# A vision tower's mixer layer on two PSUM banks, its last image by token halves, and new hand-written instruction lists

## The chip, the cores and the metric

One Trainium2 chip, one core of it. The metric is the device time of one execution in microseconds. The program runs on TensorE (PE), VectorE (DVE), ScalarE (ACT), GpSimd (POOL) and, for transfers, SyncE (SP).

## The reference

Eight images of 3 x 256 x 256 each pass a tower of three stages; rows of the image are the 256 tokens, its columns the 256 features.

```python
# tok: grey image, two 3x3 edge filters, sum of absolute values / 2
h = _L0_tok_ref(x, scharr)                     # (8, 256, 256)
# attn: quantised linear W_in -> xi, z (512 each); causal convolution of 4 taps, silu -> xs
#   dBC = bitlinear(xs, W_x); delta = softplus(bitlinear(dBC[:64], W_dt)); B, C: 16 states each
deltaA = exp(delta[..., None] * A)             # (256 tokens, 512 channels, 16 states)
BX = delta[..., None] * Bm[:, :, None, :] * xs[..., None]
hs = scan over the tokens: h = deltaA * h + BX
y = einsum('blen,bln->ble', hs, Cm) + D * xs
h = h + bitlinear(silu(z) * y, W_out)          # attn of layernorm(h)
# ffn of layernorm(h): rank 64, wide layer of 1024
h = h + (gelu((n @ U1) @ V1 + b1) @ U2) @ V2 + b2
```

## The kernel before

Channels (512 = 4 tiles of 128) lie on the partitions and tokens (256) along the free axis while the state space is computed. For each image and each of the 16 states `n` there are these steps, and they make up most of the time:

- `decay(i, n, half)` on ACT: dA = exp(delta * A), two activations of 255 columns into one of three PSUM banks of `dA`. It may run at most three halves ahead of the scan.
- `b_times_dx(i, n)`: BX = dx * B. For the states in `VECTOR_STATES` it runs on DVE, which reads the row of B from PSUM bank `Y`, where PE's `b_row` has put it, two states at a time; for the other ten states it runs on POOL, which reads B from `Bb`.
- `scan(i, n, half)` on DVE: two scans of 512 columns for a state, into a ring of four buffers `hs`.
- `c_times_h(i, n)` on POOL: hs = hs * C, with C from `Cb`.
- `add_state(i, n)` on PE: eight transposes that add the state to `y_ps` (two banks). Scan `n` waits until state `n - 4` has been added.

`dx_image(i)` (dx = xs * delta) on POOL begins an image's states. `Bb` and `Cb` are filled by transfers that SP issues (`b_rows`, `c_rows`) from a copy of B and C in memory, which `rows_out` writes from `bcT`.

Beside the states of image p run the first stage of image p+1 (grey, edges, convolution, x_silu, quantisation, dt, softplus, delta) on PSUM banks `Xa` and `Xb`, and what follows the states of image p-1 on bank `Y`: `gate`, `u_quant`, `wo_ps`, `h2_tiles`, `norm2`, `n2T`, `pT`, then the wide layer as `H_ps(i, a)` (two matmuls of 256 columns) and `gelu(i, a)` for a = 0 to 3, `q2_ps`, `out_ps`, `out_tile`, `store`. `Y` also holds the rows of B and the gate's `z_ps`.

Nothing is scheduled by a program: every engine has one list per stretch, written out by hand: `prologue()`, `phase(p)` for p = 0 to 6, and `epilogue()` for image 7. An engine does its list in that order, and each step first waits for the counters it needs. A wait thus holds back all that stands behind it on its engine. ACT must load another table of functions between the exp/ln group, silu and gelu; `preload_act_table_set` marks those places. The gelu stretch of ACT's `phase` before is:

```python
                act.preload_act_table_set("gelu_apprx_tanh_and_others")
                gelu(p - 1, 0)
                act.preload_act_table_set("natural_log_exp_and_others")
                dt_rstd(p + 1)
                decay(p, 11, 0)
                decay(p, 11, 1)
                act.preload_act_table_set("gelu_apprx_tanh_and_others")
                gelu(p - 1, 1)
                bcT_copy(p + 1)
                dtT_copy(p + 1)
                gelu(p - 1, 2)
                softplus_abs(p + 1, 0)
                gelu(p - 1, 3)
```

## Time and profile before

| | us |
|---|---|
| median of 3 runs | 664.45 (663.97 to 669.14) |
| the profiled execution | 664.39, span 662.6, mean granted clock 0.889 |
| start to `dx_image(0)` | 66.44 |
| `dx_image(0)` to `dx_image(1)` | 63.96 |
| `dx_image(1)` to `dx_image(7)` | 417.66, six periods of 67.75 to 70.59 |
| `dx_image(7)` to the last `add_state` | 74.7 |
| last `add_state` to the end | 39.8 |

`dx_image` runs once for each image (L335, eight times), and cuts the span into periods. The span is the time between the first and the last instruction; 1.8 us of the profiled execution lie outside it. A period of the middle is read as a pipeline in which four engines are each busy for 59 to 63 us of 70.

### The profile page before, as it was taken

How to read it: one execution, taken by the hardware profiler on the slowest of the kernel's cores; microseconds unless marked ns; L12 is line 12 of the kernel's file. 1: busy time of each engine (PE TensorE's matmuls, PEld its weight loads, DVE VectorE, ACT ScalarE, POOL GpSimd, SP SyncE). 2: the span in 40 equal slices, each digit the busy share in tenths (PEclk: the TensorE clock that was granted, in tenths of full speed). 3: DMA queues.
4: the chain of work that ended last, by engine and by line, in shares of the span. 5: the costliest groups of instructions: out<-in, count | busy, mean ns of one | idle time of the engine just before them, and what ended most of it. 6: DMA issues, size and time to landing. Idle time of an engine off the chain costs nothing. (4 is left out here: it accounts for less than half of the span.)

```text
span 662.6 us, 8488 instructions
## 1 busy us (share of the span) xinstructions
PE 523.8 (79%) x2820; PEld 409.2 (62%) x2820; DVE 497.5 (75%) x855; ACT 504.9 (76%) x1074; POOL 514.1 (78%) x242
## 2 busy tenths in 40 slices
PE   0876895699789878988988888997899786668656
PEld 0654774478557756776667766785678554645423
DVE  5523789699968996799689986999689968793510
ACT  4354579778987898879897998789878987567541
POOL 0600689997998799869996999789987999999500
PEclk9985997799899998899799988998999996676856
DMA  6303500150025002500232004100410014000000
GB/s 167 88 1 112 193 0 1 70 189 1 0 67 192 0 1 83 188 5 1 60 136 79 0 11 152 64 1 1 160 64 1 0 60 181 1 0 0 17 0 16
DMA packets 21854, 39.22 MB, mean 59 GB/s; under 512 B 5593, under 2 KB 15226, under 8 KB 21811
## 3 DMA queue, kind: packets, MB, share of 16 engines
q1 hardware_dynamic: 19859, 36.78, 16.1%
q10 hardware_dynamic: 1952, 1.90, 0.9%
q8 instruction: 22, 0.36, 0.2%
q14 instruction: 21, 0.17, 0.1%
HBM read 36.32 MB, written 2.36 MB: 58 GB/s over the span
## 5 line engine op out<-in xcount | busy, mean ns | idle before, releaser
L1193 DVE TENSOR_TENSOR_SCAN hs<-dA,BX 128x512 f32<-128x512 f32 x256 | 296.4, 1206 | 74.7 <-ACT dA L665 53.3
L358 POOL TENSOR_TENSOR hs<-hs,Cb 128x1024 f32<-128x1024 f32 x128 | 298.9, 2356 | 19.8 <-DVE hs L1193 19.5
L665 ACT ACTIVATE dA<-delta,A 128x255 f32<-128x255 f32 x512 | 214.8, 464 | 23.3 <-DVE hs L1193 21.2
L347 POOL TENSOR_TENSOR BX<-dx,Bb 128x1024 f32<-128x1024 f32 x80 | 187.6, 2358 | 34.1 <-DVE hs L1193 34.0
L1356 PE MATMUL y_ps<-eye_c,hs 128*128 128x128 f32 x1024 | 149.1, 299 | 17.2 <-POOL hs L358 17.0
L1356 PEld LDWEIGHTS y_ps<-eye_c,hs 128*128 128x128 f32 x1024 | 131.2, 156 | 36.8 <-POOL hs L358 23.3
L1177 DVE TENSOR_TENSOR BX<-dx,Y 128x1024 f32<-128x1024 f32 x48 | 58.0, 1214 | 5.1 <-issue 2.4
L1611 PE MATMUL Y<-PTs,V1s 65*128 65x256 f32 x128 | 45.2, 485 | 15.3 <-ACT Hs L640 10.6
L335 POOL TENSOR_TENSOR dx<-xs,delta 128x1024 f32<-128x1024 f32 x8 | 18.9, 2357 | 38.6 <-DVE delta L1113 38.6
L1611 PEld LDWEIGHTS Y<-PTs,V1s 65*128 65x128 f32 x128 | 26.1, 227 | 29.8 <-ACT Hs L640 19.8
L1401 PE MATMUL Xb<-ximg,grey_i 128*128 128x256 f32 x96 | 32.2, 505 | 5.5 <-DVE delta L1113 5.5
L1531 PE MATMUL Y<-bcT,eye_c 32*128 32x256 f32 x96 | 28.7, 420 | 6.6 <-DVE BX L1177 3.9
L640 ACT ACTIVATE Hs<-Y 128x512 f32<-128x512 f32 x32 | 19.1, 597 | 18.4 <-PE Y L1611 18.2
L1401 PEld LDWEIGHTS Xb<-ximg,grey_i 128*128 128x128 f32 x96 | 24.9, 264 | 11.6 <-issue 6.4
L1619 PE MATMUL Y<-Hs,U2s 128*64 128x256 f32 x128 | 31.5, 403 | 0.7 <-ACT Hs L640 0.7
L1465 PE MATMUL Xa<-xi,conv_i 128*128 128x256 f32 x128 | 29.8, 385 | 1.6 <-DVE xi L1031 1.2
L1465 PE MATMUL Xb<-xi,conv_i 128*128 128x256 f32 x128 | 29.0, 378 | 0.0
L1465 PEld LDWEIGHTS Xa<-xi,conv_i 128*128 128x128 f32 x128 | 23.6, 189 | 7.0 <-DVE xi L1031 4.0
L1542 PE MATMUL y_ps<-D_i,xs 128*128 128x128 f32 x128 | 18.1, 300 | 11.7 <-DVE u L1122 11.7
L1465 PEld LDWEIGHTS Xb<-xi,conv_i 128*128 128x128 f32 x128 | 24.2, 189 | 3.4
L1619 PEld LDWEIGHTS Y<-Hs,U2s 128*64 128x64 f32 x128 | 17.9, 145 | 13.6 <-ACT Hs L640 3.6
L1531 PEld LDWEIGHTS Y<-bcT,eye_c 32*128 32x128 f32 x96 | 16.9, 195 | 14.4 <-issue 12.7
(192 smaller groups left out, 829.1 us busy)
## 6 DMA issues: line engine op xcount, KB each, us to landing
Cb<-bc_dram SPq DMA_DIRECT2D x32, 512.0 KB, 4.8
ximg<-in_x_dram SPq DMA_DIRECT2D x16, 384.0 KB, 4.0
Bb<-bc_dram SPq DMA_DIRECT2D x8, 768.0 KB, 5.4
Bb<-bc_dram SPq DMA_DIRECT2D x8, 512.0 KB, 4.6
out_dram<-h SPq DMA_DIRECT2D x8, 256.0 KB, 2.3
Cb<-in_L_attn_W_in_dram ACTq DMA_DIRECT2D x1, 1024.0 KB, 6.6
BX<-in_L_attn_W_out_dram ACTq DMA_DIRECT2D x1, 512.0 KB, 10.6
xhalo<-in_x_dram SPq DMA_DIRECT2D x16, 6.0 KB
```

Of the source, the lines that this page charges most:

```text
L347: pool.tensor_tensor(BX[:, g % RING, :].rearrange("p (t w) -> p t w", t=ET), dx[:, i % 2, :, :], Bb[:, k, :].unsqueeze(1).to_broadcast([P, ...
L358: pool.tensor_tensor(part, part, Cb[:, n, :].unsqueeze(1).to_broadcast([P, ET, TOK]), ALU.mult).then_inc(S["hc_done"], 1)
L640: act.activation(Hs[:, 2 * a:2 * a + 2, :], Y[:, :].rearrange("p (t w) -> p t w", t=2), ACT.Gelu_apprx_tanh).then_inc(S["H"], 1)
L665: last = act.activation(dA[:, q % BANKS, e * TOK + 1:(e + 1) * TOK], delta[:, i % 2, et, 1:], ACT.Exp, scale=A[:, et, n:n + 1])
L1177: dve.tensor_tensor(BX[:, g % RING, :].rearrange("p (t w) -> p t w", t=ET), dx[:, i % 2, :, :], Y[:, k % 2 * TOK:(k % 2 + 1) * TOK].unsque ...
L1193: dve.tensor_tensor_scan(hs[:, g % RING, part], dA[:, q % BANKS, :], BX[:, g % RING, part], 0.0, ALU.mult, ALU.add).then_inc(S["scan"], 1)
L1356: return pe.matmul(dst, src, idn, start=start, stop=True, is_transpose=True, skip_group_check=True)
L1401: last = pe.matmul(Xb[:, r * DIM:(r + 1) * DIM], grey_i[:, c, :], ximg[:, i % 2, r, c, :], start=(c == 0), stop=(c == COLOURS - 1))
L1465: last = pe.matmul(dst, conv_i[:, et, j, :], xi[:, et, j:j + TOK], start=(j == 0), stop=(j == TAPS - 1))
L1531: last = pe.matmul(Y[:, e * TOK:(e + 1) * TOK], eye_c[0:2 * STATES, m:m + 1].to_broadcast([2 * STATES, P]), bcT[:, :], start=True, stop=True)
L1611: last = pe.matmul(Y[:, e * TOK:(e + 1) * TOK], V1s[:, ft * P:(ft + 1) * P], PTs[:, :], start=True, stop=True)
L1619: last = pe.matmul(Y[0:LOW, 0:TOK], U2s[:, ft, :], Hs[:, ft, :], start=(ft == 0), stop=(ft == FT - 1))
```

## The change

Five things are changed.

- **Wide layer on two banks.** `H_ps(i, a)` and `gelu(i, a)` use `Y` for even a and `Xb` for odd a, and `H_ps(a)` waits for gelu a-2 and no longer for a-1. `H_ps(1)` also waits until `Xb` is free of image i+2's steps.
- **Last image by token halves.** New steps `t_...` do what follows the last image's states for 128 tokens at a time, half 0 on bank `Y` and half 1 on `Xa`; the wide layer of the halves goes to four further banks (the three of `dA`, and `Xb`), four matmuls of 128 columns and one gelu of 512 columns each. It is stored in two parts.
- **Rows of B.** State 10 moves from POOL to DVE (`VECTOR_STATES` has seven), and `b_row` makes rows by transposes of the broadcast column of `bc` with 128 rows, and no longer by matmuls of `bcT` with 32. It then waits for `bc` and not for the copy `bcT`; `bc` is doubled. `scale_row` is a transpose too.
- **Gate early.** `z_ps`/`z_silu` of image p stand beside the `x_silu` of image p+1 in the middle of the phase.
- **All lists anew**, in the five engines, with the table loads in other places; at the start image 0 is loaded ahead of the weights.

```diff
-VECTOR_STATES = (0, 1, 2, 3, 8, 9)
+VECTOR_STATES = (0, 1, 2, 3, 8, 9, 10)
+ROWS_OF = ((0, 1), (2, 3), (8, 9), (10,))
...
+        tail = (Y, Xa)
+        tail_H = ((dA[:, 0, :], dA[:, 1, :]), (dA[:, 2, :], Xb[:, :]))
...
             def load_weights():
+                act.wait_ge(S["x_in0"], PER_PARITY["x_in0"])
...
             def gelu(i, a):
                 wait(act, "H_ps", i, a + 1)
-                act.activation(Hs[:, 2 * a:2 * a + 2, :], Y[:, :].rearrange("p (t w) -> p t w", t=2),
+                act.activation(Hs[:, 2 * a:2 * a + 2, :], (Y, Xb)[a % 2][:, :].rearrange("p (t w) -> p t w", t=2),
...
+            def t_gelu(lt, g):
+                wait(act, "H_ps", LAST, 2 * lt + g + 1)
+                act.activation(Hs[:, 4 * g:4 * g + 4, lt * P:(lt + 1) * P],
+                               tail_H[lt][g].rearrange("p (t w) -> p t w", t=4), ACT.Gelu_apprx_tanh
+                               ).then_inc(S["H"], 1)
...
-                wait(pe, "bcT", i, 1)
-                wait(pe, "bx_v", i, k)
+                wait(pe, "bc", i, 2)
+                wait(pe, "bx_v", i, VECTOR_STATES.index(n))
...
-                    last = pe.matmul(Y[:, e * TOK:(e + 1) * TOK], eye_c[0:2 * STATES, m:m + 1].to_broadcast([2 * STATES, P]),
-                                     bcT[:, :], start=True, stop=True)
+                for e, m in enumerate(rows):
+                    for lt in range(LT):
+                        last = transpose(Y[:, e * TOK + lt * P:e * TOK + (lt + 1) * P],
+                                         bc[:, i % 2, lt, m:m + 1].to_broadcast([P, P]), eye_c[:, :])
...
+                elif a == 1:
+                    if i + 2 < IMAGES:
+                        wait(pe, "xqT", i + 2, 2)
...
-                    wait(pe, "H", i, a)
+                    wait(pe, "H", i, a - 1)
...
+            def t_H_ps(lt, g):
+
+                if g == 0:
+                    wait(pe, "pT", LAST, lt + 1)
+                wait(pe, "scan", LAST, PER["scan"])
+                wait(pe, "H", LAST - 1, 4)
+                for e in range(4):
+                    ft = 4 * g + e
+                    last = pe.matmul(tail_H[lt][g][:, e * P:(e + 1) * P], V1s[:, ft * P:(ft + 1) * P],
+                                     PTs[:, lt * P:(lt + 1) * P], start=True, stop=True)
+                last.then_inc(S["H_ps"], 1)
...
             def z_ps(i, lt):
                 if lt == 0:
-                    wait(pe, "out", i - 1, 1)
-                    wait(pe, "bx_v", i, VECTOR_STATES.index(9) + 1)
+                    wait(pe, "h2", i - 1, 2)
+                    wait(pe, "bx_v", i, VECTOR_STATES.index(3) + 1)
```

ACT in the middle of a phase, before, from the two halves of `decay(p, 10)` to the copy of bcT. `dA` is a decay, `Hs` a gelu, `PTs` the copy ahead of the wide layer, `bcT`, `dtT` and `W` are dt and softplus of the next image:

```order
L665 ACTIVATE dA<-delta,A 128x255 x4
L770 ACT_TABLE_LOAD
L640 ACTIVATE Hs<-Y 128x512
L772 ACT_TABLE_LOAD
L485 ACTIVATE cols<-cols,eps 128x2
L487 ACTIVATE cols<-cols 128x2
L665 ACTIVATE dA<-delta,A 128x255 x4
L776 ACT_TABLE_LOAD
L640 ACTIVATE Hs<-Y 128x512
L579 ACTIVATE bcT<-Xb 32x256
```

The same place in the changed kernel (the lines have moved: L726 is decay, L647 gelu):

```order
L726 ACTIVATE dA<-delta,A 128x255 x6
L642 ACTIVATE PTs<-Y 64x256
L835 ACT_TABLE_LOAD
L647 ACTIVATE Hs<-Y 128x512
L647 ACTIVATE Hs<-Xb 128x512
L647 ACTIVATE Hs<-Y 128x512
L647 ACTIVATE Hs<-Xb 128x512
L840 ACT_TABLE_LOAD
L493 ACTIVATE cols<-cols,eps 128x2
L495 ACTIVATE cols<-cols 128x2
L726 ACTIVATE dA<-delta,A 128x255 x8
```

The gelus stand together between two table loads, and six decays (three halves) stand right ahead of them and four halves behind.

PE at the same place, before; `y_ps<-eye_c,hs` is `add_state`, eight to a state:

```order
L1611 MATMUL Y<-PTs,V1s 128x256 x2
L1490 MATMUL Xa<-WxT,xqT 128x96 x8
L1356 MATMUL y_ps<-eye_c,hs 128x128 x8
L1611 MATMUL Y<-PTs,V1s 128x256 x2
L1356 MATMUL Xb<-eye_c,bc 32x128 x2
L1356 MATMUL y_ps<-eye_c,hs 128x128 x16
L1356 MATMUL Xa<-eye_c,dtd 64x128 x2
L1611 MATMUL Y<-PTs,V1s 128x256 x2
L1515 MATMUL Xb<-dtT,WdtT 128x256 x2
L1611 MATMUL Y<-PTs,V1s 128x256 x2
```

And in the changed kernel:

```order
L1462 MATMUL y_ps<-eye_c,hs 128x128 x8
L1722 MATMUL Y<-PTs,V1s 128x256 x2
L1722 MATMUL Xb<-PTs,V1s 128x256 x2
L1722 MATMUL Y<-PTs,V1s 128x256 x2
L1722 MATMUL Xb<-PTs,V1s 128x256 x2
L1462 MATMUL y_ps<-eye_c,hs 128x128 x8
L1730 MATMUL Y<-Hs,U2s 64x256 x8
L1462 MATMUL Xa<-eye_c,dtd 64x128 x2
L1462 MATMUL Xb<-eye_c,bc 32x128 x2
```

The four `H_ps` come in one piece, alternating banks, and the transposes of dt and bc of the next image come behind `q2_ps`.

The gate on PE, before: it stands behind `out_ps` and grey of a later image, and `add_state(p, 11)` stands between its halves:

```order
L1626 MATMUL Y<-V2s,QTs 128x256 x2
L1401 MATMUL Xb<-ximg,grey_i 128x256 x6
L1638 MATMUL Y<-WinT,qT 128x512 x2
L1356 MATMUL y_ps<-eye_c,hs 128x128 x8
L1638 MATMUL Y<-WinT,qT 128x512 x2
```

In the changed kernel it has moved to the transposes of xs, behind `add_state(p, 3)`:

```order
L1462 MATMUL y_ps<-eye_c,hs 128x128 x8
L1803 MATMUL Y<-WinT,qT 128x512 x2
L1462 MATMUL Xa<-eye_c,xs 128x128 x4
L1462 MATMUL Xb<-eye_c,xs 128x128 x4
L1803 MATMUL Y<-WinT,qT 128x512 x2
L1462 MATMUL Y<-eye_c,bc 128x128 x4
```

What stood between `out_ps` and `add_state(p, 11)` for the gate is gone, and `b_row(p, 8)` now stands behind both halves of it.

## Rows read from the trace of the kernel before

**Rows 1.** Page, part 1: busy time of each engine over the span

```profile
PE 523.8 (79%) x2820; PEld 409.2 (62%) x2820; DVE 497.5 (75%) x855; ACT 504.9 (76%) x1074; POOL 514.1 (78%) x242
```

**Rows 2.** Windows between the `dx_image` starts: stretch, length, busy us, PEclk, DMA

```profile
66.44:130.40 63.96, 47.17 (x251) 38.24 (x250) 51.98 (x82) 50.01 (x108) 55.62 (x24) 0.87 0.19 67
...
268.04:338.63 70.59, 62.02 (x350) 49.43 (x349) 59.74 (x99) 60.62 (x132) 62.71 (x28) 0.93 0.19 65
...
478.65:548.06 69.41, 58.85 (x345) 46.34 (x343) 60.37 (x101) 61.15 (x134) 62.64 (x28) 0.97 0.11 37
548.06:622.80 74.74, 53.94 (x264) 41.90 (x264) 53.10 (x59) 48.34 (x99) 69.61 (x31) 0.73 0.10 39
622.80:662.60 39.80, 22.42 (x60) 12.39 (x60) 6.12 (x17) 12.26 (x23) 0.00 (x0) 0.61 0.02 7
0.00:66.44 66.44, 38.40 (x171) 29.57 (x172) 27.39 (x106) 31.06 (x56) 12.89 (x26) 0.84 0.33 92
```

**Rows 3.** Waits of DVE, 268.04 to 338.63: us in total, times, longest

```profile
DVE hs L1193 <- ACT dA L665: 6.6, 4, 5.6
DVE hs L1193 <- issue: 3.0, 1, 3.0
```

**Rows 4.** Timeline 317 to 332, the gelu stretch: start, us, engine, line

```profile
317.50 0.43 DVE L991 TENSOR_SCALAR cols<-cols,w_stat 128x1 f32<-128x1 f32 x2
...
317.86 1.28 ACT L770 ACT_TABLE_LOAD   x1
...
319.15 0.60 ACT L640 ACTIVATE Hs<-Y 128x512 f32<-128x512 f32 x1
...
320.01 1.21 DVE L1193 TENSOR_TENSOR_SCAN hs<-dA,BX 128x512 f32<-128x512 f32 x1
...
321.06 0.29 ACT L485 ACTIVATE cols<-cols,eps 128x2 f32<-128x2 f32 x1
...
327.57 1.13 PE L1611 MATMUL Y<-PTs,V1s 65*128 65x256 f32 x4
...
331.65 4.63 DVE L1193 TENSOR_TENSOR_SCAN hs<-dA,BX 128x512 f32<-128x512 f32 x4 [5.63 <-ACT dA L665]
```

**Rows 5.** Groups by shape, 268.04 to 338.63: busy us, mean ns, idle before

```profile
L1193 DVE TENSOR_TENSOR_SCAN hs<-dA,BX 128x512 f32<-128x512 f32 x32 | 37.1, 1207 | 9.7 <-ACT dA L665 6.6 <-issue 3.0
...
L347 POOL TENSOR_TENSOR BX<-dx,Bb 128x1024 f32<-128x1024 f32 x10 | 23.4, 2356 | 5.1 <-DVE hs L1193 5.1
...
L1177 DVE TENSOR_TENSOR BX<-dx,Y 128x1024 f32<-128x1024 f32 x6 | 7.3, 1214 | 0.1
```

**Rows 6.** Timeline at 272: the second half of the gate's scans

```profile
272.52 0.61 PE L1638 MATMUL Y<-WinT,qT 128*128 128x512 bf16 x2
272.70 2.34 DVE L1193 TENSOR_TENSOR_SCAN hs<-dA,BX 128x512 f32<-128x512 f32 x2 [3.03 <-issue]
```

**Rows 7.** Timeline of the start, 7 to 46

```profile
7.37 2.29 DVE L957 TENSOR_REDUCE w_part<-Cb 128x1 f32<-128x2048 f32 x1 [3.51 <-DMA Cb<-in_L_attn_W_in_dram]
...
15.65 9.89 POOL L325 TENSOR_SCALAR conv_i<-ident,cws 128x128 f32<-128x128 f32 x16 [14.21 <-DMA A<-in_L_attn_A_log_dram]
...
16.93 4.99 PE L1401 MATMUL Xb<-ximg,grey_i 128*128 128x256 f32 x12
...
36.70 1.03 PE L1452 MATMUL Xa<-qT,WinT 128*128 128x256 bf16 x4
```

**Rows 8.** Timeline of the end, 621 to 660

```profile
621.70 1.09 PE L1356 MATMUL y_ps<-eye_c,hs 128*128 128x128 f32 x8
...
636.53 1.11 PE L1356 MATMUL Y<-eye_c,n 128*128 128x128 f32 x4 [4.35 <-ACT n L623]
...
640.76 2.07 PE L1611 MATMUL Y<-PTs,V1s 65*128 65x256 f32 x4 [0.47 <-ACT PTs L635]
...
651.80 5.83 PE L1619 MATMUL Y<-Hs,U2s 128*64 128x256 f32 x16 [0.69 <-ACT Hs L640]
...
659.27 0.69 DVE L1166 TENSOR_TENSOR h<-Y,h 128x512 f32<-128x512 f32 x1 [23.92 <-PE Y L1626]
```

More of the change, by code:

```diff
@@ L307, in _ @@
             epilogue()
-            for s in range(2):
-                sp.wait_ge(S[f"stored{s}"], PER_PARITY["stored0"] * IMAGES // 2)
+            sp.wait_ge(S["stored0"], PER_PARITY["stored0"] * (IMAGES // 2))
+            sp.wait_ge(S["stored1"], PER_PARITY["stored1"] * (IMAGES // 2 + 1))
         @block.gpsimd
@@ new lines, in t_n2T_copy, with t_pT_copy @@
+            def t_n2T_copy(lt):
+                wait(act, "n2T_ps", LAST, lt + 1)
+                act.activation(n2T[:, :, lt * P:(lt + 1) * P], tail[lt][:, 0:KT * P].rearrange("p (k w) -> p k w", k=KT),
+                               ACT.Copy).then_inc(S["n2T"], 1)
+            def t_pT_copy(lt):
+                wait(act, "pT_ps", LAST, lt + 1)
+                act.activation(PTs[0:LOW, lt * P:(lt + 1) * P], tail[lt][0:LOW, 0:P], ACT.Copy).then_inc(S["pT"], 1)
+            def t_gelu(lt, g):
[3 more added lines that the diff above has]
+                               ).then_inc(S["H"], 1)
@@ L654, in decay, with t_q2_copy @@
+            def t_q2_copy(lt):
+                wait(act, "q2_ps", LAST, lt + 1)
+                act.activation(QTs[0:LOW, lt * P:(lt + 1) * P], tail[lt][0:LOW, 0:P], ACT.Copy).then_inc(S["q2"], 1)
             @of_image
@@ L788, in phase @@
                 decay(p, 13, 1)
+                dtT_copy(p + 1)
+                bcT_copy(p + 1)
+                q2_copy(p - 1)
+                decay(p, 14, 0)
+                decay(p, 14, 1)
+                softplus_abs(p + 1, 0)
+                softplus_abs(p + 1, 1)
                 softplus_exp(p + 1, 0)
@@ L1168, in b_times_dx, with t_neg, t_add @@
+            def t_neg(lt):
+                wait(dve, "h2_f", LAST, lt + 1)
+                dve.tensor_scalar(col["h2_neg"][:, lt:lt + 1], mv[:, lt, 0:1], col["h2_base"][:, lt:lt + 1], -1.0,
+                                  ALU.mult, ALU.mult).then_inc(S["h2_neg"], 1)
+            def t_add(lt):
+                wait(dve, "out_ps", LAST, lt + 1)
+                part = h2[:, LAST % 2, lt, :]
+                dve.tensor_tensor(part, tail[lt][:, 0:DIM], part, ALU.add).then_inc(S["out"], 1)
             @of_image
@@ L1338, in epilogue @@
                 out_tile(6)
-                gate(7, 0)
-                gate(7, 1)
-                u_scale(7)
-                os_out(7)
-                h2_tiles(7)
-                h2_neg(7)
-                out_tile(7)
+                t_gate(0)
+                t_gate(1)
+                t_scale(0)
+                t_scale(1)
+                t_h2(0)
+                t_h2(1)
+                t_neg(0)
+                t_neg(1)
+                t_add(0)
+                t_add(1)
             prologue()
@@ L1628, in out_ps, with t_uqT_ps, t_wo @@
                 last.then_inc(S["out_ps"], 1)
+            def t_uqT_ps(lt):
+                wait(pe, "uq", LAST, lt + 1)
+                if lt == 0:
+                    wait(pe, "out", LAST - 1, 1)
+                else:
+                    wait(pe, "delta", LAST, 2)
+                for et in range(ET):
+                    last = transpose(tail[lt][:, et * P:(et + 1) * P], u[:, lt, et * P:(et + 1) * P], eye_c[:, :])
+                last.then_inc(S["uqT_ps"], 1)
+            def t_wo(lt):
+                wait(pe, "uqT", LAST, lt + 1)
+                for et in range(ET):
+                    last = pe.matmul(tail[lt][:, 0:DIM], uqT[:, et, lt, :], WoutT[:, et, :], start=(et == 0),
+                                     stop=(et == ET - 1))
+                last.then_inc(S["wo_ps"], 1)
@@ new lines, in t_n2T_ps, with t_pT_ps @@
+            def t_n2T_ps(lt):
+                wait(pe, "n2", LAST, lt + 1)
+                for k in range(KT):
+                    last = transpose(tail[lt][:, k * P:(k + 1) * P], n2[:, lt, k * P:(k + 1) * P], eye_c[:, :])
+                last.then_inc(S["n2T_ps"], 1)
+            def t_pT_ps(lt):
+                wait(pe, "n2T", LAST, lt + 1)
+                for k in range(KT):
+                    last = pe.matmul(tail[lt][0:LOW, 0:P], U1s[:, k, :], n2T[:, k, lt * P:(lt + 1) * P], start=(k == 0),
+                                     stop=(k == KT - 1))
+                last.then_inc(S["pT_ps"], 1)
@@ new lines, in t_q2_ps, with t_out_ps @@
+            def t_q2_ps(lt):
+                wait(pe, "H", LAST, 2 * lt + 2)
+                for ft in range(FT):
+                    last = pe.matmul(tail[lt][0:LOW, 0:P], U2s[:, ft, :], Hs[:, ft, lt * P:(lt + 1) * P], start=(ft == 0),
+                                     stop=(ft == FT - 1))
+                last.then_inc(S["q2_ps"], 1)
+            def t_out_ps(lt):
+                wait(pe, "q2", LAST, lt + 1)
+                pe.matmul(tail[lt][:, 0:DIM], QTs[:, lt * P:(lt + 1) * P], V2s[:, :], start=True, stop=True
+                          ).then_inc(S["out_ps"], 1)
@@ L1662, in prologue @@
                 bcT_ps(0)
+                b_row(0, 0)
                 dtT_ps(0)
```

500 lines of the change are left out of this document (279 added, 221 removed).

## The prediction

> **What bounds the kernel now.** I read the page's busy times first [rows 1]: four engines lie between 497 and 524 us of 662.6, so none is full over the span and the stages must be told apart. The starts of `dx_image` cut the span into a start of 66.44 us, a first period of 63.96, six full ones of 69.6 on average, the last image's states in 74.7 and a tail of 39.8 [rows 2]. In a full period DVE is busy for 59.7 to 60.4 us, ACT 60.6 to 61.2, PE 58.9 to 62.0 and POOL 62.6 to 62.7, of some 70. POOL has the highest count, yet 7 to 8 us of idle, so the period is set by waits that run round the engines.
>
> The view of waits tells which [rows 3]. DVE stands still for some 9.7 us, nearly all ahead of a scan: 6.6 for decays of ACT, of which 5.6 in one piece, and 3.0 in one piece that the profile puts down to nothing. The timeline gives both a place. The 5.63 us lie behind the gelus 1 to 3 [rows 4]: ACT may be only three halves ahead of the scans, so DVE has three scans stored and then starves while ACT goes through two table loads, three gelus and their waits. The 3.03 us lie at `z_ps` [rows 6]: PE holds `add_state(p, 11)` behind the gate, the gate waits for `out_tile`, and the scan waits for the state to be added. In the last image's period it is another picture: POOL is busy for 69.6 of 74.7 us [rows 2] and bounds it. The tail is one chain without an engine that is full: PE is busy for 22.4 of 39.8 us at a mean granted clock of 0.61 [rows 2].
>
> **The change part by part.** The sum is made against the profiled execution, 664.39 us, which is the median of the runs (664.45) to within 0.1.
>
> *Gelu stretch of a full period.* In the new list six decays (three halves, up to state 11) stand ahead of the gelus and one pair of table loads is left. From the copy of PTs PE can fill both banks behind the first table load: two `H_ps` of 1.13 us [rows 4], and two more after that, 4.5 us together; the last gelu (0.60) ends at 5.2, the load back at 6.5, dt_rstd (two small activations, the first of 0.29, so some 0.5) at 7.0. ACT finishes the last decay ahead of it about 1.1 us after the scan that it waited for, and the copy takes 0.4, which makes 8.5 us from that scan. DVE has in hand three scans at 37.1/32 = 1.16 us [rows 5], the dt steps from 317.50 to 320.01 (2.5 us) [rows 4] and dt_round (0.5): 6.5 us. Then `dt_values` waits for dt_rstd: a stall of 2.0 us in place of 5.6. The bound below is 0.5 (ACT further ahead), above 5.6 (PE's queue holds the matmuls up so that two banks bring nothing).
>
> *Gate.* The 3.03 us [rows 6] go, since `z_ps` no longer waits for `out_tile`. Its new place has a price that no row shows: silu, the two gates and the sums of squares make one stretch of ACT without decays, some 7 us with both loads, and `b_row(8)` on PE, hence `b_times_dx(8)` on DVE, waits for the second gate. DVE has h2_tiles, x_amax and three scans to do meanwhile, about as long. Nearest row: the stall it replaces, 3.0; below, nothing. I take 1.6.
>
> *Softplus.* All five steps now stand behind `decay(14)`, and `delta_tile` waits for the last of them. ACT needs about as long as DVE's stored scans; I take 1.0 us, between 0 and 2.
>
> *Loads of tables.* Eight a period become four: 4 x 1.28 = 5.1 us of ACT [rows 4]. That is off the path by itself; it pays by letting ACT catch up ahead of the stretches above, so nothing more is counted. In the trace the first gelu starts at 319.15, 0.01 us after its load's end (317.86 + 1.28), so a switch costs its load alone here. The Trainium skill (ScalarE: Activation LUTs, section What ACT_TABLE_LOAD costs) has about 1.28 us for the load and a drain of 1.38 besides, 2.66 for each switch; by it ACT would be given 10.6 us back in a period and not 5.1. The trace agrees on the load and doesn't show the drain.
>
> *State 10.* POOL loses one product of 2.36 us, DVE gains one of 1.21 [rows 5]; rows of B by 14 transposes at 1.09/8 us [rows 8] are 1.9 us of PE, spread over four places behind DVE's own reads.
>
> A full period by DVE's count is then 60.1 + 1.2 = 61.3 busy and 2.0 + 1.6 + 1.0 idle: **65.9 us** in place of 69.6. POOL with 60.3 and a few waits for scans fits under that; PE at 60 with its waits nearly fills it. Six periods: **-22**. Ends: 62.8 a period with hardly a stall (-41 in all) and 70.3 when the two stalls stay as they are and state 10 comes on top (+4).
>
> *First period.* No image lies behind it, so there are no gelus; DVE is busy for 52.0 of 64.0 us [rows 2]. The gate's wait goes, state 10 comes: **-1.5**, from 0 to -4.
>
> *Last image's states.* POOL is full, and loses 2.36 us: **-2.4**, from 0 (its waits for scans grow) to -5. The gelus of image 6 stand in one piece and starve DVE once more, but POOL has products of four states queued then.
>
> *Start.* Before, grey of image 0 begins at 16.93 behind the weights, and the first matmul with W_in is at 36.70 [rows 7]. Now the image is loaded first and the weights after it. By the rows: the image is there at about 6; W_in, landing 6.7 us after its issue, at about 13; grey takes 5.0; the edges then wait for the halo, issued behind the channel constants, until some 14.5. From there edges, mean and sign of W_in, and quantisation lead to `xi_ps` at about 29, 8 us earlier. POOL's diagonals (9.9 us and four more products) end at some 23 and don't hold the convolution. Given back: three weight steps and a table load now stand between the silus and ahead of `x_rstd`, 2.5 us. **-5.5**, from -2 to -10.
>
> *Tail.* In halves, with no bank shared between neighbours. The quantised gate's chain to norm2 overlaps half 0 with half 1: n2T's transposes begin at 633 and not at 636.5 [rows 8] (scans, sums and scales of 256 or 512 columns each half as long, DVE and ACT side by side). pT and its copies end at 636.0 for PE. Then PE has sixteen `H` matmuls of 128 columns, as many columns as before: 4 x 2.07 = 8.3 us without the 0.69 us that it now waits for each gelu; last gelu at 645.0 against 651.8. The two q2 take 5.8 together as before, out and the add of a half 0.9: end at 651.9 against 659.96 (659.27 + 0.69). **-8.1**, from -6 (a hand-over of 0.5 us at more places than I count) to -13.
>
> Sum: -22 - 1.5 - 2.4 - 5.5 - 8.1 = -39.5, so 664.4 - 39.5 = **625 us**.
>
> **The rivals.**
>
> *The clock in the tail.* A block of four H matmul records takes 2.07 us at the end [rows 8] and 1.13 in the middle [rows 4]: 1.2 and 2.4 GHz. The tail's matmuls are broken by waits at each bank before, and PE is idle for half of it [rows 2]; now H and q2 run for 14 us in one piece. If the clock rises half-way, the second half's H (4.1) and q2 (5.8) halve: 5 us less, **620**. For it: PE's pauses of 4 us ahead of each step [rows 8] are gone from 636 on. Against it: q2 before is 5.83 us unbroken at the low clock to its end. The Trainium skill (TensorE: Matmul & The Clock Gate, Part 1) says that the throttled state is the default and that activity releases it, which speaks for this rival.
>
> *The period does not shrink.* The stalls only change places: H waits on PE behind `add_state(8)`, whose product POOL delivers late, so gelus are as slow as before, and DVE starves for 5 us behind them; the gate's stall is back at `b_row(8)`. Period 68.5 to 70, six periods -7 to +2, with the rest -17.5: **643**. For it: PE stands at 60 of 66 us and each wait of it holds everything back. Against: three halves are now decayed right ahead.
>
> *The floor.* ACT with 56 us of work is always ahead, all stalls shrink to 1.5: 62.8 a period, six -41, the rest -17.5: **606**. Against it: POOL with 60.3 us waits for the scans at several states by its order.
>
> *Slower than before.* `bcT_ps`, hence `bcT_copy` and `rows_out`, now stand behind q2 and `decay(13)`, some 10 us nearer to the next image's first states, and SP issues two other transfers and a halo ahead of `b_rows`. If B and C for the next image come late, POOL's first products wait, and the whole ring with them. It costs what they are late by, in seven periods: with -17.5 elsewhere it must be over 2.5 us a period on top of a period that didn't shrink. At 4 us late, **675**. Against: DMA engines are busy for 11 to 24% in a period [rows 2].
>
> *That it doesn't do what it says*: bank `Xb` may be free only late (H_ps(1) waits for xqT of the next image), which leaves one bank; that is inside the second rival.
>
> **How the numbers follow.** Forecast 0.46, risen clock 0.20, unshrunk period 0.17, floor 0.14, slower 0.03. The likeliest case is 625. The range takes in the uncertainties of start (-2 to -10), tail and stalls (2 us a period either way, 12 in all), and reaches to the floor below and the unshrunk period above: **605 to 646**. A measurement of this kernel can tell about 1% from no change: faster by over 1% 0.95, within it 0.03, slower 0.02.
>
> **What would show it.** In the changed kernel's profile: `dx_image` 5 us earlier and then 66 us apart; DVE idle before scans down to 4 to 5 us a period, no piece over 3; POOL's share of the last image's period still the highest; the tail 31.7 us. It goes wrong where full periods come out above 68 (the stalls have moved) or below 64 (I counted stalls that ACT's lead hides), and where the first `dx_image` is before 57 or after 64.

## The result, and the profile of the changed kernel

The changed kernel takes 622.94 us, median of 4 runs (622.32 to 623.39), against 666.64 for the kernel before in 4 runs that alternate with them (663.97 to 669.14). The ratio is 0.934 (95%: 0.930 to 0.939). The forecast was 625 (605 to 646). The profiled execution took 622.32 us, with a span of 620.5. Measured once more beside two experiments, the same kernel took 616.2 (median of 6 runs, 613.46 to 622.77). Its ratio, 0.927 (0.922 to 0.931), leaves out the slow one of the six, 622.77, which took as long as the four of the first measurement and had their clock, 0.879. So two medians of one kernel lie 1.1% apart, and an effect below some 7 us on a median is not told from nothing below. Two profiled executions whose periods agree to a few hundredths can be compared more finely.

The kernel before spreads too: its runs lie at 662 to 665 us or at 668 to 670, and the 666.6 is the middle of two of each. Against the profiled execution of before, which the forecast went by, the change gives 42.1 us.

The page's busy times come first, for comparison with [rows 1]; PEld is the loading of weights.

```profile
PE 503.5 (81%) x2856; PEld 412.7 (67%) x2856; DVE 504.6 (81%) x866; ACT 465.0 (75%) x1050; POOL 495.9 (80%) x234
```

ACT lost 40 us, POOL 18; DVE gained 7 and now leads. The windows between the `dx_image` starts answer to [rows 2]: stretch, length, busy time of PE, PEld, DVE, ACT and POOL, granted clock, share of DMA. The third and fourth row are two periods that follow each other.

```profile
0.00:57.75 57.75, 37.68 (x169) 28.95 (x170) 26.96 (x106) 29.22 (x55) 12.94 (x26) 0.80 0.29 75
57.75:119.14 61.39, 48.59 (x261) 40.01 (x260) 53.31 (x83) 47.03 (x107) 53.31 (x23) 0.83 0.25 87
251.88:317.59 65.71, 57.11 (x350) 47.18 (x349) 60.79 (x101) 55.56 (x129) 60.43 (x27) 0.95 0.21 69
317.59:385.05 67.46, 59.22 (x350) 48.51 (x349) 60.89 (x101) 55.68 (x129) 60.36 (x26) 0.92 0.21 68
518.20:589.81 71.61, 48.03 (x246) 39.46 (x246) 52.98 (x59) 43.37 (x93) 67.25 (x29) 0.76 0.11 38
589.81:620.50 30.69, 21.18 (x97) 17.92 (x96) 6.78 (x20) 12.13 (x29) 0.00 (x0) 0.61 0.05 18
```

| | before | after | difference | forecast |
|---|---|---|---|---|
| start | 66.4 | 57.8 | -8.7 | -5.5 (-2 to -10) |
| first period | 64.0 | 61.4 | -2.6 | -1.5 (0 to -4) |
| six full periods | 417.7 | 399.1 | -18.6 | -22 (-41 to +4) |
| last image's states | 74.7 | 71.6 | -3.1 | -2.4 (0 to -5) |
| tail | 39.8 | 30.7 | -9.1 | -8.1 (-6 to -13) |

What DVE waits for, in the two full periods in turn (us in total, times, longest), is to be held against [rows 3], where 6.6 and 3.0 stood.

```profile
DVE cols L1051 <- ACT cols L495: 3.0, 1, 3.0
DVE delta L1173 <- ACT W L607: 0.3, 1, 0.3
...
DVE cols L1051 <- ACT cols L495: 3.1, 1, 3.1
DVE delta L1173 <- ACT W L607: 1.1, 1, 1.1
DVE hs L1294 <- ACT dA L726: 0.8, 1, 0.8
```

No scan waits 5 us for a decay any more. The largest wait is that of `dt_values` for dt_rstd (L1051 for L495). Behind it the two periods differ: softplus (L1173) comes 0.3 late in the first and 1.1 in the second, and one decay in the second only. ACT's timeline in that second period (start, us, line; in brackets the idle time ahead) shows the gelu stretch of [rows 4] anew.

```profile
365.99 0.38 ACT L642 ACTIVATE PTs<-Y 64x256 f32<-64x256 f32 x1
...
367.68 0.60 ACT L647 ACTIVATE Hs<-Y 128x512 f32<-128x512 f32 x1
368.45 0.60 ACT L647 ACTIVATE Hs<-Xb 128x512 f32<-128x512 f32 x1 [0.17 <-PE Xb L1722]
369.75 0.60 ACT L647 ACTIVATE Hs<-Y 128x512 f32<-128x512 f32 x1 [0.71 <-PE Y L1722]
371.46 0.60 ACT L647 ACTIVATE Hs<-Xb 128x512 f32<-128x512 f32 x1 [1.11 <-PE Xb L1722]
372.07 1.28 ACT L840 ACT_TABLE_LOAD   x1
...
373.70 0.20 ACT L495 ACTIVATE cols<-cols 128x2 f32<-128x2 f32 x1
```

The gelus now come one behind the other, with 0.17, 0.71 and 1.11 us between them. The growing gaps have their cause on PE. Its timeline for the first of the two periods, and for the second behind the line of dots:

```profile
304.60 1.03 PE L1722 MATMUL Xb<-PTs,V1s 65*128 65x256 f32 x4
...
306.43 3.67 PE L1730 MATMUL Y<-Hs,U2s 128*64 128x256 f32 x16
...
369.51 1.91 PE L1722 MATMUL Xb<-PTs,V1s 65*128 65x256 f32 x4
...
373.06 5.05 PE L1730 MATMUL Y<-Hs,U2s 128*64 128x256 f32 x16
```

The instructions are the same. The fourth `H_ps` takes 1.03 us in one and 1.91 in the other, and q2 3.67 and 5.05: 2.4 and 1.2 GHz (q2 crosses from one to the other). The six full periods are 65.3, 67.5, 65.7, 67.5, 65.7 and 67.5.

The first of the two periods has a stretch at 1.2 GHz as well, but earlier. It lies at 294 to 301, ahead of the wide layer, and makes `pT` on PE slow, so that the copy of PTs comes 0.73 us late:

```profile
299.21 1.85 PE L1704 MATMUL Y<-n2T,U1s 128*64 128x256 f32 x4
...
301.09 0.38 ACT L642 ACTIVATE PTs<-Y 64x256 f32<-64x256 f32 x1 [0.73 <-PE Y L1704]
```

`pT` took 1.08 us at 2.4 GHz in the second period. The longer periods thus have two slow stretches (358 to 363 and 369 to 376) and the shorter ones one. In the first full period, 65.3 us with a clock of 0.97, neither `pT` nor H is slow, and DVE waits a microsecond less:

```profile
DVE cols L1051 <- ACT cols L495: 2.0, 1, 2.0
```

In the tail, PE from the last copies of pT on (all H matmuls, then q2 of the halves), to be held against [rows 8]:

```profile
602.71 5.49 PE L1779 MATMUL dA<-PTs,V1s 65*128 65x128 f32 x24
608.00 1.92 PE L1779 MATMUL Xb<-PTs,V1s 65*128 65x128 f32 x8
609.84 3.68 PE L1786 MATMUL Y<-Hs,U2s 128*64 128x128 f32 x16
613.31 2.66 PE L1786 MATMUL Xa<-Hs,U2s 128*64 128x128 f32 x16
```

PE doesn't stop for ACT any more: it is busy without a break from 599.65 to 617. The four blocks of H take 7.2 us, 1.8 each, and the two q2 differ, 3.68 and 2.66. The windows over the end of q2 say why:

```profile
614.00:615.00 1.00, 1.00 (x7) 1.00 (x6) 0.00 (x0) 0.00 (x0) 0.00 (x0) 0.59 0.00 0
615.00:616.00 1.00, 1.00 (x10) 0.83 (x8) 0.00 (x0) 0.00 (x0) 0.00 (x0) 1.00 0.00 0
```

The granted clock is 0.50 up to 614.8, and 1.00 from there: it rises with a last piece of q2 left. In the second profile of the same kernel it rises earlier, 12 us behind the start of the unbroken stretch and within the first q2:

```profile
604.63 2.98 PE L1786 MATMUL Y<-Hs,U2s 128*64 128x128 f32 x16
607.44 1.91 PE L1786 MATMUL Xa<-Hs,U2s 128*64 128x128 f32 x16
```

The tail is 29.3 us there and not 30.7.

### The profile page after: what moved, and what is told of

Read it like the earlier page. It is cut to its first block and busy times, and to the rows that moved or that the text cites. A ratio compares the mean times of both kernels' runs of the same rounds, so it can differ in the third digit from the quotient of the medians.

```text
span 620.5 us, 8569 instructions
## 1 busy us (share of the span) xinstructions
PE 503.5 (81%) x2856; PEld 412.7 (67%) x2856; DVE 504.6 (81%) x866; ACT 465.0 (75%) x1050; POOL 495.9 (80%) x234
## 5 line engine op out<-in xcount | busy, mean ns | idle before, releaser
L726 ACT ACTIVATE dA<-delta,A 128x255 f32<-128x255 f32 x512 | 214.6, 464 | 32.9 <-DVE hs L1294 31.3
L356 POOL TENSOR_TENSOR BX<-dx,Bb 128x1024 f32<-128x1024 f32 x72 | 169.0, 2358 | 14.5 <-DVE hs L1294 14.5
L1462 PE MATMUL y_ps<-eye_c,hs 128*128 128x128 f32 x1024 | 141.8, 292 | 13.7 <-POOL hs L367 13.7
L1462 PEld LDWEIGHTS y_ps<-eye_c,hs 128*128 128x128 f32 x1024 | 127.1, 152 | 25.7 <-POOL hs L367 16.4
L1278 DVE TENSOR_TENSOR BX<-dx,Y 128x1024 f32<-128x1024 f32 x56 | 67.0, 1210 | 6.9 <-issue 2.5
L1462 PE MATMUL Y<-eye_c,bc 128*128 128x128 f32 x112 | 20.6, 306 | 27.8 <-DVE BX L1278 17.0
L1462 PEld LDWEIGHTS Y<-eye_c,bc 128*128 128x128 f32 x112 | 14.1, 152 | 34.2 <-issue 33.4
L1507 PE MATMUL Xb<-ximg,grey_i 128*128 128x256 f32 x96 | 28.4, 456 | 8.6 <-DMA ximg<-in_x_dram 5.3
L1649 PEld LDWEIGHTS y_ps<-D_i,xs 128*128 128x128 f32 x128 | 16.6, 209 | 20.5 <-DVE u L1182 20.5
L1524 PE MATMUL Xa<-gp,band 128*128 128x256 f32 x96 | 23.9, 385 | 4.4 <-issue 2.5
L1051 DVE TENSOR_SCALAR cols<-cols,w_stat 128x1 f32<-128x1 f32 x48 | 10.7, 263 | 17.1 <-ACT cols L495 17.1
```

The costliest lines, as they stand in the source:

```text
L356: pool.tensor_tensor(BX[:, g % RING, :].rearrange("p (t w) -> p t w", t=ET), dx[:, i % 2, :, :], Bb[:, k, :].unsqueeze(1).to_broadcast([P, ...
L726: last = act.activation(dA[:, q % BANKS, e * TOK + 1:(e + 1) * TOK], delta[:, i % 2, et, 1:], ACT.Exp, scale=A[:, et, n:n + 1])
L1278: dve.tensor_tensor(BX[:, g % RING, :].rearrange("p (t w) -> p t w", t=ET), dx[:, i % 2, :, :], Y[:, at * TOK:(at + 1) * TOK].unsqueeze(1) ...
L1462: return pe.matmul(dst, src, idn, start=start, stop=True, is_transpose=True, skip_group_check=True)
L1507: last = pe.matmul(Xb[:, r * DIM:(r + 1) * DIM], grey_i[:, c, :], ximg[:, i % 2, r, c, :], start=(c == 0), stop=(c == COLOURS - 1))
L1524: pe.matmul(dst, band[:, k, dj, :], gp[:, lt, dj:dj + DIM], start=(dj == 0), stop=False)
```

## The experiments

All are the changed kernel with one edit, unless said otherwise. Differences are taken against 622.9; against the second measurement, 616.2, they are 7 greater. Only the rows of B and "both edits" ran on one chip with the second measurement. "Full periods" are the second to the seventh.

**One bank for the wide layer.** H and gelu use `Y` alone, within the new lists.

```diff
-                act.activation(Hs[:, 2 * a:2 * a + 2, :], (Y, Xb)[a % 2][:, :].rearrange("p (t w) -> p t w", t=2),
+                act.activation(Hs[:, 2 * a:2 * a + 2, :], Y[:, :].rearrange("p (t w) -> p t w", t=2),
...
-                    wait(pe, "H", i, a - 1)
+                    wait(pe, "H", i, a)
```

> The changed kernel with H_ps and gelu on bank Y alone again, each matmul pair waiting for the gelu before it; all lists stay as they are. If the second bank matters, each image's wide layer takes some 1.6 to 3 us more (2.1 us a pair and gelu in place of 1.1 to 1.7), DVE's wait at dt_values grows from 3.1 us by as much, and the time rises by 10 to 18 us, to 633 to 641. If the gain of the gelu stretch comes from the grouping of decays and table loads and the bank is beside the point, the time stays within 3 us of 623.

Measured: 653.4 us (649.2 to 657.2), ratio 0.980 (0.972 to 0.988), +30. Full periods take 71.6 on average. One of them in windows:

```profile
264.29:335.94 71.65, 62.34 (x350) 50.41 (x349) 61.00 (x101) 55.87 (x129) 60.39 (x26) 0.88 0.20 64
```

DVE's longest wait in it:

```profile
DVE cols L1051 <- ACT cols L495: 6.4, 1, 6.4
```

ACT's gelu stretch in the period ahead of it:

```profile
242.25 0.38 ACT L642 ACTIVATE PTs<-Y 64x256 f32<-64x256 f32 x1 [0.66 <-PE Y L1704]
...
247.77 0.60 ACT L647 ACTIVATE Hs<-Y 128x512 f32<-128x512 f32 x1 [1.22 <-PE Y L1717]
250.29 0.60 ACT L647 ACTIVATE Hs<-Y 128x512 f32<-128x512 f32 x1 [1.92 <-PE Y L1717]
...
252.53 0.20 ACT L495 ACTIVATE cols<-cols 128x2 f32<-128x2 f32 x1
```

From the copy's end to dt_rstd's it is 10.1 us and not 7.5, and the wait of `dt_values` is 6.4 and not 3.1. That is 3.3 of the 5.1 us by which a period grew. The rest is for the most part in waits for decays (1.5) and softplus (1.1), which come in each period now and not in every other. The clock is lower as well (0.88 and not 0.92 to 0.95; gelu waits 1.92 us for the last H, and 1.22 for the one before). The cost had been priced at 10 to 18 us, and is above that. So of all that was taken back singly the second bank is worth most; grouping the gelus without it leaves the stall as long as it was, 6.4 against 5.6. With 71.6 us the new lists on one bank are even slower in full periods than the kernel before with its 69.6: the lists need the second bank. The converse, two banks in the old lists, was not run.

**The old tail.** The last image is treated whole, with the steps of all other images; the two-bank wide layer stays.

```diff
-                t_H_ps(0, 0)
-                t_H_ps(0, 1)
...
+                H_ps(7, 0)
+                H_ps(7, 1)
```

> The changed kernel with the last image's post stage as in the kernel before (whole image; wide layer on Y and Xb). If the halves are what shortened the tail by 9.1 us, the tail is 38 to 39 us again (1 to 2 us less than before because the wide layer still has two banks), and the time is 630 to 632. If the tail gained by the gate's earlier place and the clock, the tail stays under 34 and the time under 627.

Measured: 628.2 us (621.1 to 629.1), ratio 0.940 (0.931 to 0.948), +5; states end at 589.98 and the span at 625.5. The tail is 35.5 us, between 39.8 before and 30.7 after. Its H matmuls on PE:

```profile
607.58 2.07 PE L1713 MATMUL Y<-PTs,V1s 65*128 65x256 f32 x4 [0.47 <-ACT PTs L641]
...
612.86 1.91 PE L1713 MATMUL Xb<-PTs,V1s 65*128 65x256 f32 x4
```

The four run on two banks without a gap. The full periods are those of the first profile to 0.03 us, so the two profiles can be compared: halves are worth 4.8 us, and 4.3 come from the rest (two banks, lists). Neither range had this: 38 to 39 us for the tail if it was the halves alone, under 34 if it was not.

**The gate late.** Both halves of `z_ps` and `z_silu` go back to the phase's end, with a pair of table loads of their own; their waits on the gate's readers go with them.

```diff
                 decay(p, 15, 1)
+                act.preload_act_table_set("silu_and_others")
+                z_silu(p, 0)
+                z_silu(p, 1)
                 gray(p + 2)
+                act.preload_act_table_set("natural_log_exp_and_others")
```

> The changed kernel with z_ps and z_silu at the end of the phase again, behind out_ps and grey, with the two table loads that this needs. If the gate's wait was one of the two large stalls, a period grows by 2 to 3.5 us and the time by 14 to 24 us, to 637 to 647, with a piece of 2 to 3 us of DVE idle before the scans of state 15. If ACT's slack of 11 us a period hides it, the time grows by less than 4 us.

Measured: 632.8 us (632.1 to 634.4), ratio 0.950 (0.945 to 0.954), +10. Full periods are 68.2 to 68.3, the first 69.0. DVE's waits in one of them (the lines have moved by two):

```profile
DVE cols L1053 <- ACT cols L495: 3.3, 1, 3.3
DVE BX L1280 <- issue: 2.9, 1, 2.9
```

A wait of 2.9 us, put down to nothing as in [rows 3], is back ahead of the next image's first product. The period grew by 1.9 us on average, and the time by less than the 14 to 24 expected: softplus and decays, late by 1.1 and 0.8 in every other period of the changed kernel, are late by 0.4 at most. The run has two table loads more in each period besides, so the 1.9 is not the gate's wait alone.

**Two more table loads**, between the second and the third gelu.

```diff
                 gelu(p - 1, 1)
+                act.preload_act_table_set("natural_log_exp_and_others")
+                act.preload_act_table_set("gelu_apprx_tanh_and_others")
                 gelu(p - 1, 2)
```

> The changed kernel with one more pair of table loads between the second and the third gelu of each phase and nothing else. The pair costs 2.57 us on ACT, of which up to 1.8 us lie in the waits for H_ps that are there now. If ACT's gelu stretch is what DVE waits for, the time rises by 1 to 2.6 us for each of six images, 6 to 16 us, to 629 to 639. If the stall is set by PE (H_ps and q2), it rises by less than 3 us. With a drain behind each load the pair would cost 5.3 us and the time would rise by over 20 us.

Measured: 630.7 us (630.1 to 631.0), ratio 0.946 (0.941 to 0.951), +8. The wait of `dt_values` in one period is this:

```profile
DVE cols L1053 <- ACT cols L495: 4.9, 1, 4.9
```

ACT's timeline in the gelu stretch:

```profile
307.87 0.60 ACT L647 ACTIVATE Hs<-Xb 128x512 f32<-128x512 f32 x1 [0.27 <-PE Xb L1724]
308.48 1.28 ACT L838 ACT_TABLE_LOAD   x1
309.77 1.28 ACT L839 ACT_TABLE_LOAD   x1
311.06 0.60 ACT L647 ACTIVATE Hs<-Y 128x512 f32<-128x512 f32 x1
```

The pair takes 2.6 us from gelu to gelu, of which some 0.7 stand in place of a wait for H; the stall grew by 1.9 and the periods from 66.5 to 68.3 (the last five), 68.1 on average. No time beside the loads is seen.

**State 10 on POOL again** (six vector states, no row of B for state 10).

```diff
-VECTOR_STATES = (0, 1, 2, 3, 8, 9, 10)
-ROWS_OF = ((0, 1), (2, 3), (8, 9), (10,))
+VECTOR_STATES = (0, 1, 2, 3, 8, 9)
+ROWS_OF = ((0, 1), (2, 3), (8, 9))
```

> The changed kernel with state 10 on POOL again (b_times_dx(10) ahead of b_times_dx(11), no third row group). POOL's work in a full period goes from 60.4 to 62.7 us, DVE's from 60.9 to 59.7. If DVE's count sets the period as in the sum, it falls by 1.2 us a period and the time is 613 to 620. If POOL's products are part of the ring that sets it, in the last image's period above all, where POOL is full, the time rises: 2.4 us there and 0.5 to 2 a period, 628 to 637.

Measured: 618.7 us (613.5 to 619.2), ratio 0.929 (0.924 to 0.934). This lies between the two measurements of the changed kernel, so although it is in the range for DVE's count (613 to 620), it doesn't show that the count is what matters. A period has 62.7 us of POOL and 60.0 of DVE and takes 65.9: moving the state brought nothing that can be seen.

**Rows of B by matmuls** of `bcT`, as before, in the new lists.

```diff
-                wait(pe, "bc", i, 2)
+                wait(pe, "bcT", i, 1)
...
-                    for lt in range(LT):
-                        last = transpose(Y[:, e * TOK + lt * P:e * TOK + (lt + 1) * P],
-                                         bc[:, i % 2, lt, m:m + 1].to_broadcast([P, P]), eye_c[:, :])
+                    last = pe.matmul(Y[:, e * TOK:(e + 1) * TOK], eye_c[0:2 * STATES, m:m + 1].to_broadcast([2 * STATES, P]),
+                                     bcT[:, :], start=True, stop=True)
```

The copy of bcT also waits until the rows of the image before have been made, which it need not in the changed kernel.

> The changed kernel with the rows of B made by matmuls of bcT again, in the same places of the lists. PE's rows cost more (14 records of 0.27 us at 256 columns for 14 of 0.15) and wait for bcT, which is copied well ahead of them. If the transposes carried a part of the gain: 1 to 2 us a period more, 630 to 637. If not, as the sum had it: 621 to 626.

Measured: 626.3 us (623.9 to 627.7), ratio 0.941 (0.938 to 0.945), with 616.2 for the changed kernel on the same chip: +10 there, +3 against the first measurement. DVE's waits for rows over four periods:

```profile
DVE BX L1279 <- issue: 3.0, 4, 0.8
DVE BX L1279 <- PE Y L1638: 2.9, 4, 0.7
```

With transposes one such wait of 0.2 is left in a period; here there are two, of 1.5 together, while the wait of `dt_values` is 1.7 and not 2.0 to 3.3. Full periods are 66.6 on average, against 65.5 in the second profile of the changed kernel and 66.5 in the first. So the transposes are worth some 1 us a period by the one and nothing by the other; 626.3 lies on the edge of the range for nothing.

**The weights not held back** at the start: ACT issues them without waiting for image 0.

```diff
             def load_weights():
-                act.wait_ge(S["x_in0"], PER_PARITY["x_in0"])
                 act.dma_start(Win_raw, W_in.rearrange("(t q) d -> q t d", q=P)).then_inc(S["w_in0"], 16)
```

> The changed kernel without ACT's wait for image 0, so that the weights are loaded beside it. If the image ahead of the weights is what made the start 8.7 us shorter, the first dx_image is 3 to 6 us later (61 to 64) and the time 626 to 629. If it is the lists' order (grey and edges not behind the weights), the first dx_image stays at 58 or comes earlier by up to 3 us, since W_in lands at 7 us and not at 13, and the time is 620 to 623.

Measured: 625.3 us (620.9 to 628.2), ratio 0.940 (0.935 to 0.946). The first `dx_image` is at 63.6, against 57.8 and 60.1 in the two profiles of the changed kernel. The full periods are those of the first profile to 0.02 us. PE's first matmuls, which begin at 5.25 in the changed kernel:

```profile
9.48 4.64 PE L1506 MATMUL Xb<-ximg,grey_i 128*128 128x256 f32 x12 [9.48 <-DMA ximg<-in_x_dram]
```

The image comes 4.2 us later when the weights are loaded beside it. The medians can't tell what the wait is worth (+2, or +9). The profiles can: this one took 628.2 us and the first 622.3, and the 5.9 between them are the 5.8 by which `dx_image` comes later. Against the second profile it is 3.5. So the wait is 3.5 to 5.8 of the 6.4 to 8.7 us that the start gained.

**A decay ahead of dt_rstd.** The largest stall left is `dt_values`; a scan is put ahead of it, and the decay for that ahead of dt_rstd.

```diff
+                decay(p, 12, 0)
                 dt_rstd(p + 1)
-                decay(p, 12, 0)
...
+                scan(p, 12, 0)
                 dt_values(p + 1)
-                scan(p, 12, 0)
```

> The changed kernel with decay(12, 0) ahead of dt_rstd on ACT and scan(12, 0) ahead of dt_values on DVE in each phase. DVE's wait in the gelu stretch (3.1 us) then ends one decay after the table load and not behind dt_rstd, 0.1 us earlier, and dt_values no longer delays the scan by 0.9, but comes 1.1 us later itself, and with it dtT and softplus. If DVE's own time counts: 0.5 us a period less, 619 to 621. If the chain dt to softplus to delta decides, nothing or 0.5 us a period more: 622 to 626.

Measured: 617.2 us (616.7 to 619.7), ratio 0.928 (0.924 to 0.933). Full periods are 64.9 to 67.5. DVE's longest wait, in one of them, is now ahead of the scan:

```profile
DVE hs L1294 <- ACT dA L726: 2.9, 1, 2.9
```

Both ranges, 619 to 621 and 622 to 626, were built on 622.9. The time is inside the spread of the changed kernel: not told from it. With state 10 on POOL besides (both edits):

> decay_first and state10_pool together. State 10 on POOL took 4 us off the changed kernel and decay_first 6. If both work by taking work from DVE's chain (1.2 us of products, 1 us of waiting a period), they add up: 610 to 615. If POOL with 62.7 us a period is now what bounds, the second brings nothing: 616 to 620.

Measured: 621.3 us (6 runs, 615.7 to 624.0), ratio 0.933 (0.929 to 0.937). No gain either, and the hope for an additive one (610 to 615) falls; it is also 1 us above the other range, 616 to 620.

**dt ahead of q2.** The edit above, and on PE the transposes of dt and bc and both `dpre_ps` ahead of q2, on ACT the copy of q2 behind softplus.

```diff
                 add_state(p, 9)
-                q2_ps(p - 1)
+                bcT_ps(p + 1)
                 dtT_ps(p + 1)
-                bcT_ps(p + 1)
                 add_state(p, 10)
...
                 dpre_ps(p + 1, 1)
+                q2_ps(p - 1)
                 add_state(p, 11)
```

> As decay_first, and on PE the transposes of bc and dt and both dpre ahead of q2_ps, with q2_copy behind softplus on ACT. The five microseconds of q2 at the low clock then no longer stand ahead of dt: ACT's wait for dtT (1.4 us in every second period) and DVE's waits for decay and softplus behind it (0.8 and 1.1 us) go. If they are on the path: 1 to 2 us a period less, 611 to 617. If the period is held by something else (POOL's ring, or out_ps and grey that now come later on PE), the time stays at 620 to 624 or rises by up to 4 us.

Measured: 664.5 us (10 runs, 663.1 to 665.6), ratio 0.999 (0.997 to 1.002), +42, and +47 against the edit it builds on; full periods 68.9 to 74.4, clock 0.843. No theory had this. PE's timeline:

```profile
327.81 0.41 PE L1462 MATMUL Xa<-eye_c,dtd 128*64 128x128 f32 x2 [3.98 <-DVE dtd L1164]
...
333.17 4.71 PE L1730 MATMUL Y<-Hs,U2s 128*64 128x256 f32 x16
```

PE's window ahead of that, and DVE's longest wait in the next period:

```profile
322.00:328.00 6.00, 2.02 (x16) 1.49 (x15) 2.29 (x6) 5.67 (x13) 6.00 (x3) 1.00 0.00 0
```

```profile
DVE h L1226 <- PE Y L1737: 3.9, 1, 3.9
```

Without q2 PE has nothing to do while dt is on its way: it stands still for 3.98 us, and is busy for 2.0 of 6.0 us. Behind that the clock falls, and is low from 328.5 to 335.2: the two dpre take 2.07 and 1.91 us and q2, begun at low clock, 4.71, where they take 1.1, 1.0 and 3.67 at 2.4 GHz. `out_tile` on DVE, which stands behind q2, its copy and `out_ps`, then waits 3.9; in the changed kernel it doesn't wait. So q2 comes later for two reasons, its new place behind the pause and the slow clock, and the run doesn't part them. That the pause made the clock fall isn't shown either: in the changed kernel the clock falls right behind the following window too, in which PE was busy for 5.4 of 6 us and never idle for more than 0.56 at a time.

```profile
363.00:369.00 6.00, 5.44 (x35) 3.89 (x34) 5.97 (x12) 5.80 (x12) 6.00 (x4) 1.00 0.00 0
```

**q2 in two parts**, the first ahead of `add_state(9)`, the second behind the transposes of dt and bc; with the decay ahead of dt_rstd.

```diff
+                wait(pe, "H", p - 1, 3)
+                q2_ps(p - 1, 0)
                 add_state(p, 9)
-                q2_ps(p - 1)
                 dtT_ps(p + 1)
                 bcT_ps(p + 1)
+                q2_ps(p - 1, 1)
```

> As decay_first, with q2_ps in two parts of four matmuls: the first right behind the third gelu and ahead of add_state(9), the second behind the transposes of dt and bc. PE then has work while it waits for the last gelu, and dt is not behind the whole q2. If q2 ahead of dt is a part of the period's slower form (ACT waiting 1.4 us for dtT, DVE 0.8 and 1.1 behind it), periods come out at 64 to 65.5 throughout and the time at 608 to 614. If the wait at dt_values and the clock decide alone, it spreads over 613 to 623 as the changed kernel does.

Measured: 635.3 us (6 runs, 632.4 to 636.0), ratio 0.954 (0.950 to 0.958), +12, and +18 against the edit it builds on; neither range (608 to 614, 613 to 623) had it. Full periods are 67.8 to 70.7. In one of them DVE's longest wait is this:

```profile
DVE hs L1294 <- ACT dA L726: 3.9, 2, 3.4
```

That wait is the one of the decay taken first, 2.9 there and 3.4 here. New is that DVE waits 1.5 to 1.7 us for softplus, and 0.2 there. Why it costs that much wasn't followed further.

**The changed kernel again**, beside the rows of B and both edits.

> The changed kernel itself once more, on the same chip as the two beside it: 622 to 624, and over 628 if the chip's state moves it as it seems to move others, whose runs spread by 6 us.

Measured: 616.2 us, as told above, 6 below the range expected, at a mean granted clock of 0.886 over the profiled execution against 0.879 in the first. Its quickest period:

```profile
384.04:448.75 64.71, 55.88 (x349) 46.37 (x349) 60.78 (x101) 55.50 (x129) 60.45 (x27) 0.97 0.22 70
```

All instructions are those of the periods above, with a clock of 0.97 and not 0.92 or 0.95, and it is 1.0 to 2.8 us shorter. The wait of `dt_values` in it is 2.0 us again, with H and `pT` at 2.4 GHz; over the six full periods of this profile it is 2.0 three times, and 2.5, 2.9 and 3.3.

No version run here beats the changed kernel beyond its own spread.

## Why the prediction was right

**The sum** came within 2 us of the measured time, and that is in part luck: the six full periods gave 3.4 us less than forecast, and the other four terms 6.0 more, half of it at the start. Each term lies in its own range.

**The largest term** was built on two stalls that go and three that stay. Both went. What stayed measures 2.0 us at `dt_values` in the first full period and 3.0 to 3.1 in the five behind it (forecast 2.0), some 0.9 at the gate (1.6) and 0.3 or 1.9 at and behind softplus (1.0). In all DVE is idle for 5.8 us a period, before 9.8, and not for the 4.6 of the sum. It is busy for 60.8 us (61.3): I had read 60.1 off four of the six periods before, and their mean is 59.8. The mean period is 66.5 and not 65.9, which is -18.6 and not -22.

The term that was mis-sized is the gelu stretch, and the step that failed in it is the clock: I took every matmul there at 2.4 GHz. Where the rows bear that out, the stall is the 2.0 us forecast, in the first full period and in three of the second profile. Elsewhere a slow stretch adds 0.5 to 1.3 us to it, by one of two ways: in the longer periods the last H take 1.4 and 1.9 us, and dt_rstd ends 7.5 us behind the copy of PTs (forecast 7.0, and 6.4 at the high clock); in the shorter ones that is 6.6 us, but `pT` takes 1.85 us and the copy itself comes 0.7 late. In the second profile all H are at 2.4 GHz and only `pT` differs: it takes 1.08 us where the stall is 2.0, and 1.34, 1.77 and 1.97 where it is 2.5, 2.9 and 3.3. This is read from rows of one kernel; no run set the clock. "No piece over 3" was missed by 0.1.

**Where the gain comes from.** One bank costs 30 us in the new lists, a late gate 10, a pair of table loads 8. These don't add up to the -18.6 of the six periods, and need not: each is taken away from lists that lean on the others. The gate's net gain was forecast at 3.0 - 1.6 = 1.4 us a period; the late gate with its two loads costs 1.9. The grouping of the gelus between one pair of loads was never undone by itself.

**Loads.** A pair of loads is 2.6 us between two gelus. The Trainium skill (ScalarE: Activation LUTs, section What ACT_TABLE_LOAD costs) has a drain behind each load, by which a pair would take an estimated 5.3. The trace agrees on the load alone, as [rows 4] had it.

**State 10** was right as a balance; that it was needed isn't shown. POOL with 62.7 us fits under a period of 65.9 as well as DVE with 60.8.

**First period and last image** came out near enough, -2.6 and -3.1 for -1.5 and -2.4; no run tested them by themselves. POOL lost its one product (69.61 to 67.25 us) and still bounds the last image.

**Start.** The chain was as forecast and 1 to 2 us earlier at each step: the image at 5.25 (6), the edges at 12.6 (14.5), `xi_ps` at 26.7 (29). That is 2.3 of the 3.2 us by which 8.7 exceeds 5.5; in the second profile it gave 6.4.

**Tail.** The sum was right (-9.1 for -8.1), and so were its parts. From the last `add_state` to the first H it is 18.0 us before, 17.6 with the old tail on two banks and 12.9 after; from there to the end 21.8, 17.9 and 17.8. So the halves bring 4.7 us, all ahead of H (forecast 4.8), and two banks with the new lists 3.9 behind it (3.3).

**The rivals.** The clock does rise in the tail, as the first rival had it, but only at 614.8, with 1.2 us of q2 left. All of H and the first q2 run at 0.50, so what it gives is about 1 us in place of 5, and the stretch's mean is 0.61 as before. In the second profile the two q2 take 2.98 and 1.91 us in place of 3.68 and 2.66, and it gives 1.4 more. So its mechanism is there, but worth 1 to 2.4 us. Two of my readings were wrong: q2 before doesn't run at the low clock to its end, since the clock rises at 656.2, 1.4 us ahead of it; and of PE's pauses ahead of its steps [rows 8] shows just one of over 4 us, while those from 637 on are 0.5 to 0.7. The Trainium skill (TensorE: Matmul & The Clock Gate, Part 1) has activity as what releases the throttle. The trace agrees in so far as each rise falls into unbroken work; but 15 us of it stand ahead of the rise here, 12 in the second profile and 4.4 before, so these traces don't let one say when it comes. The period did shrink, by 3.1 us, and its floor of 62.8 was not reached: dt_rstd stays behind four gelus, and the shortest period seen is 64.7. Transfers of B and C came in time: no wait of DVE, ACT, PE or POOL in a full period is put down to them. DVE's idle time in the two periods shown, 4.9 and 6.6 us, is on and above the 4 to 5 that the prediction named as its sign.

**What stays open.** Where the clock falls can be read (294 to 301 in a shorter period, 358 to 363 and 369 to 376 in a longer one); why there, and why in every other period, isn't known. That the longer stalls and the low clock in the one-bank run feed each other fits its rows, but no run held one of them fixed. Whether taking the decay first brings anything is open too: the effect forecast is no larger than the spread.
